# Middle mixture of experts: the down products run one expert further behind the gate and up products

### Which function is being tuned?

```
x = layernorm(x)                              # 8192 tokens, 256 features
scores = sigmoid(x @ gate_w.T)                # 8 experts
cw = weights of the 4 best experts out of the 2 best groups, normalised, times 2.5
for each of 8 experts and one shared expert:
    y_e = (silu(x @ Wg[e]) * (x @ Wu[e])) @ Wd[e]      # 256 -> 128 -> 256
out = shared + sum over e of cw[:, e] * y_e
```

### Which lines change?

PE runs one expert further ahead: step e is now `down(e)`, `gate_up(e + 3)`. DVE's step becomes `accumulate(e - 1)`, `h_lo_sub(e + 1)`, `times_up(e + 2)`; ACT's becomes `h_hi_copy(e + 1)`, `silu(e + 2)`. Indexes past 8 go to the next sequence. Before the loop, expert 0's high and low parts and expert 1's silu and product are made in advance, and PE makes three experts' gate and up products. Buffers, semaphores, the steps of the next sequence's preparation and SP's and POOL's queues stay.

```diff
-    AHEAD = 2
+    AHEAD = 3
...
             silu(0, 0, 0)
+            h_hi_copy(0, 0, 0)
+            silu(0, 0, 1)
 
             def body(it, par):
                 for e in range(E):
-                    h_hi_copy(it, par, e)
-                    if e + 1 < E:
-                        silu(it, par, e + 1)
-                    elif not last_step(it):
-                        silu(it + 1, 1 - par, 0)
+                    for stage, later in ((h_hi_copy, e + 1), (silu, e + 2)):
+                        if later < E:
+                            stage(it, par, later)
+                        elif not last_step(it):
+                            stage(it + 1, 1 - par, later - E)
...
             times_up(0, 0, 0)
+            h_lo_sub(0, 0, 0)
+            times_up(0, 0, 1)
 
             def body(it, par):
                 order.step(it)
                 for e in range(E):
-                    h_lo_sub(it, par, e)
                     if e:
                         accumulate(it, par, e - 1)
-                    if e + 1 < E:
-                        times_up(it, par, e + 1)
-                    elif not last_step(it):
-                        times_up(it + 1, 1 - par, 0)
+                    for stage, later in ((h_lo_sub, e + 1), (times_up, e + 2)):
+                        if later < E:
+                            stage(it, par, later)
+                        elif not last_step(it):
+                            stage(it + 1, 1 - par, later - E)
```

### What did one profiled run look like?

How to read it: one execution, slowest core, us unless ns; L and a number is a source line. 1 busy time by engine, 2 the same in 40 slices (tenths; PEclk the granted TensorE clock), 3 DMA queues, 4 the chain that set the end, 5 groups by cost and what they waited for, 6 DMA issues and landing times. The chain is left out here.

```text
span 4828.2 us, 147864 instructions
## 1 busy us (share of the span) xinstructions
PE 4069.7 (84%) x60532; PEld 3223.2 (67%) x60628; DVE 3098.1 (64%) x7362; ACT 2455.8 (51%) x5553; POOL 2304.5 (48%) x2383
## 2 busy tenths in 40 slices
PE   3888888888888986888888589999999988999669
PEld 2676777677667775777777366666666666666568
DVE  3777777767677775677767555555555555555357
ACT  3555555555454542333323366666666666666436
POOL 4666566666665640000000355555555555555365
PEclk8999999999999998999999799999999999999759
DMA  2222222221222111000000100000000000000134
GB/s 84 54 49 60 63 48 51 65 60 47 51 69 50 46 43 49 27 18 26 18 27 13 61 10 10 10 10 10 10 10 10 10 18 10 10 10 6 62 133 139
DMA packets 152814, 188.09 MB, mean 39 GB/s; under 512 B 28254, under 2 KB 113377, under 8 KB 150753
## 3 DMA queue, kind: packets, MB, share of 16 engines
q1 hardware_dynamic: 145680, 162.05, 12.4%
q0 software_dynamic: 6480, 16.92, 1.0%
HBM read 68.48 MB, written 44.19 MB: 23 GB/s over the span
## 5 line engine op out<-in xcount | busy, mean ns | idle before, releaser
L1575 POOL TENSOR_TENSOR c_prob<-c_prob,c_inv 128x512 f32<-128x512 f32 (+1 forms) x512 | 477.3, 946 | 608.7 <-DVE c_inv L1844 599.1
L1658 ACT ACTIVATE c_prob<-c_s_ps,c_nmax 128x256 f32<-128x256 f32 (+1 forms) x1024 | 457.8, 462 | 228.7 <-DVE c_nmax L1839 226.7
L1839 DVE TENSOR_REDUCE c_nmax<-c_s_ps 128x2 f32<-128x512 f32 (+1 forms) x512 | 316.9, 620 | 272.6 <-PE c_s_ps L2048 268.3
L848 POOL TENSOR_TENSOR a_swap<-a_swap,a_sin 128x512 f32<-128x512 f32 x128 | 201.1, 1571 | 542.1 <-DMA a_swap<-a_raw 542.1
L2060 PE MATMUL c_t_ps<-c_ident,c_prob 128*128 128x128 f32 x1792 | 289.7, 278 | 76.5 <-POOL c_prob L1575 71.3
L212 POOL TENSOR_TENSOR b_var<-b_mv,b_eps 128x4 f32<-128x4 f32 x16 | 8.5, 532 | 693.0 <-DVE b_mv L304 692.9
L2060 PEld LDWEIGHTS c_t_ps<-c_ident,c_prob 128*128 128x128 f32 x1792 | 207.4, 141 | 177.8 <-POOL c_prob L1575 127.6
L889 ACT COPY a_raw<-a_w_ps 128x512 f32<-128x512 f32 x256 | 150.1, 586 | 339.8 <-PE a_w_ps L74 339.5
L1669 ACT COPY c_pT<-c_t_ps 128x512 f32<-128x512 f32 (+1 forms) x512 | 281.4, 550 | 57.2 <-PE c_ab_ps L2080 48.7
L1170 PE MATMUL a_w_ps<-a_mem,a_sT 64*32 64x65 f32 x14848 | 217.4, 226 | 95.9 <-issue 92.4
L2048 PE MATMUL c_s_ps<-c_k,c_q 128*128 128x512 f32 (+1 forms) x512 | 271.5, 530 | 5.2 <-ACT c_prob L1658 5.2
(11 more groups left out here) (405 smaller groups left out, 13686.5 us busy)
## 6 DMA issues: line engine op xcount, KB each, us to landing
a_swap<-a_raw SPq DMA_DIRECT2D x1024, 64.0 KB
d_xb<-sorted_rows SPq DMA_DIRECT2D x71, 130.0 KB
a_x_ln<-x SPq DMA_DIRECT2D x128, 64.0 KB, 2.1
a_acc<-x SPq DMA_DIRECT2D x64, 128.0 KB
after_attn<-a_acc SPq DMA_DIRECT2D x64, 128.0 KB, 2.4
b_x_in<-after_attn SPq DMA_DIRECT2D x16, 512.0 KB, 4.5
after_ffn<-b_acc SPq DMA_DIRECT2D x16, 512.0 KB, 3.2
c_x_in<-after_ffn SPq DMA_DIRECT2D x16, 512.0 KB, 4.6
```

Of the source, the lines that this page charges most:

```text
L848: nc.gpsimd.tensor_tensor(q_sw, q_sw, table(sin), ALU.mult)
L1575: nc.gpsimd.tensor_tensor(p, p, inv[:, n % 4].unsqueeze(2).to_broadcast([P, 2, KB])[:, :, keys_of(i)], ALU.mult).then_inc(norm_ready, 1)
L1658: last = nc.scalar.activation(prob[:, n % 4, h, keys_of(i)], s_ps[:, n % 2, h, keys_of(i)], ACT.Exp, bias=nmax[:, n % 4, h:h + 1], accum_o ...
L1839: nc.vector.tensor_reduce(nmax[:, n % 4], s_ps[:, n % 2, :, keys_of(i)], AX.X, ALU.max, negate=True).then_inc(max_ready, 1)
```

### What were the times without the change?

| | |
|---|---|
| median of 3 runs | 4868.71 us |
| the profiled execution | 4830.12 us, of which span 4828.2 us |
| PE, PEld, DVE, ACT, POOL busy | 84%, 67%, 64%, 51%, 48% of the span |
| granted TensorE clock, mean | 0.950 of full speed |
| first mixture (PE's first gate product to the last store) | 1880 to 2655 us |

### Faster or slower?

| | median (runs) | lowest to highest |
|---|---|---|
| before | 4869.67 us (4) | 4868.36 to 4871.19 |
| changed | 4834.14 us (4) | 4823.41 to 4839.88 |

A forecast was written before the change was run, and what follows sets the result against it. PE is the fullest engine, 679 of the first mixture's 775 us, stopping where `down` waits mostly for `accumulate`. Gains 9.2 + 9.2 + 8.1 + 1 = 27.4 us taken from 4868.7 give 4841 us, range 4822 to 4856.

The forecast's parts named there:

- all 44 waits: PE's waits before `down` for `accumulate` in the first mixture: they stay, shortened by one low part, 0.58 to 0.61 us.
- The sum for the mixture: All gains in the first mixture: two places at 15 × 0.61, one at 14 × 0.58, ends 1, together 27.4 us.
- steps 5 and 7: `down` waiting for `accumulate` behind the next sequence's preparation: the low part leaves the loop, 0.61 us each, 9.2 us per step.
- step 1: `down` waiting for `accumulate(0)` behind last accumulate, store, load and statistics: the low part goes, 14 × 0.58 = 8.1 us.
- the turns: Where DVE's loop turns: six waits of PE for the low part, 7.3 us, go, but are worth nothing.
- The way from step 5 to 7: Time between these two steps' `down` on PE: 10.25 us before, 9.64 after, just above nothing spare in DVE's 9.65.
- the lookahead itself: The greater distances on ACT and the rest of PE: all costed at nothing.
- The clock: PE's clock falls after 8 of the 14 waits for `accumulate(0)`, losing at most 16.8 us: no change taken.
- a possible gain: Rival: shorter waits away from turns leave the clock at 2.4 GHz, 16.8 us gained, 4824 us; chance 0.10.
- the 96 us without PE work: First mixture, 775 us with 679 us of PE work: the rest is all a new order could win.
- The median: Timed runs lay 38.6 us above the profiled execution; carried over unchanged, 4802.7 profiled becomes 4841 us.

The follow-up runs named there:

- e3: The changed kernel with the low part of expert e+1 put back ahead of `accumulate(e-1)`, lookahead of three kept: 4876.34 us, 0.9991 of before.
- e4: The changed kernel with the load of the sequence after the next issued ahead of the store: 4791.30 us, 0.9809 of before.
- e5: The changed kernel with `accumulate(e)` moved to step e, ahead of the preparation, loads as before: 4762.48 us, 0.9841 of before.
- e8: e6 with the router's weights moved ahead of `accumulate(8)` instead of behind it: 4750.37 us, 0.9801 of before.
- e6: The changed kernel with both `accumulate` ahead of the preparation and the load ahead of the store: 4751.99 us, 0.9797 of before.

### Why was the prediction right, step by step?

The mechanism was right, and e3 shows it: `y_ps` with one buffer kept all 44 waits, and one low part left each. The sum for the mixture, 27.4 us, was measured as 27.7 and 27.4. That it came out this close is partly luck, for two terms miss in opposite directions: steps 5 and 7 gave 1.8 to 2.0 us less than forecast, step 1 and the turns 0.7 to 2.8 us more. The terms, from the single waits of each profile:

- *Steps 5 and 7.* Forecast 0.61 us less a wait; the 30 waits went from 1.49 to 0.95 us on the mean. That makes 16.3 us in all where 18.3 were forecast. The rows above (0.93 and 0.94) are of another sequence than the earlier trace rows, where 1.04 and 0.85 were forecast, and the waits at step 5 differ from sequence to sequence (1.38 to 1.69 us before). Part of the miss is, as far as the rows tell, the 0.21 us that `accumulate` now waits for the last instruction of the preparation (14 times at each step). The way from step 5 to 7 is 2021.95 - 2012.24 = 9.71 us, forecast 9.64.
- *Step 1.* Forecast 0.58 us less a wait. The loop itself became 10.12 - 9.57 = 0.55 us shorter, but the eight waits away from turns went from 3.14 to 2.31 us, some 0.8 less. e3 divides this: with the low part put back these eight are 2.89 us, so 0.58 us are the low part and about 0.25 the lookahead itself, which the prediction put at nothing.
- *Turns.* The wait for the low part went, as said. That this is worth nothing by itself is shown by e3 too: there PE waits for no low part either, and the waits behind turns are 3.70 us on the mean, where the two waits of before made 3.66 together. In the changed kernel they are 2.94. The waits at step 1 and at the turns together became 10.9 us shorter in the first pair of profiles and 8.8 in the second, where 8.1 were forecast.
- *The clock.* Forecast no change, with falls behind 8 of 14 waits. Ten of fourteen fall now, nine windows at 0.79 and one at 0.57:

```profile
2179.70:2187.70 8.00, 6.96 (x46) 6.35 (x47) 7.68 (x23) 2.40 (x4) 1.21 (x2) 1.00 0.00 1
2226.60:2234.60 8.00, 7.01 (x25) 6.06 (x26) 6.25 (x20) 0.62 (x1) 1.21 (x2) 0.57 0.00 0
...
2463.30:2471.30 8.00, 7.00 (x35) 6.05 (x36) 6.57 (x21) 1.29 (x3) 1.21 (x2) 0.79 0.00 1
```

By the same reckoning that is 9 × 1.68 + 3.44 = 18.6 us, 1.8 more than before. My reason for a possible gain, that waits of 2.7 us would spare the clock, was wrong: the last row follows a wait of 2.32 us. The Trainium skill (TensorE: Matmul & The Clock Gate, HAM oscillation) has the stream restart cold after every wait in a kernel whose bursts of matmuls are shorter than the DMA waits between them. The prediction read it without that condition. Here some 47 us lie between two step 1 waits, and the trace shows a fall at 10 of 14, and none in e4, where the longest wait at steps 5 and 7 is about 1 us. The clock also shows that the 96 us without PE work were not all that a new order could win: in e4 the falls are gone, and PE's busy time itself is 659 us, where the earlier trace rows have 679.
- *The median.* The forecast was 4841 and the measured time 4834 us. Carrying the difference between profile and median over was right for the mixture and blind to the rest, which moves by 59 us between executions of one program: the changed profile took 4834.0 us and not the 4802.7 that the prediction gave it. So the median says little about the sum; the mixture tests it.

### What carries over to other kernels?

In this kernel running an engine further ahead helped only where it took work out of the loop that PE waited for: so write down the loop that closes on the scarce buffer (here one `y_ps`), and count which instructions a new order takes out of it. Lookahead is then a means: it was worth 27 us with one instruction taken out, about 4 without, and some 50 more once `accumulate` passed the preparation (e5). Before that, look at a queue in which a load stands behind a store it doesn't depend on: one exchanged pair was worth 55 us with either lookahead.

### What did the runs show that I had not expected?

A turn of DVE's hardware loop cost 1.3 to 1.9 us where four long accumulates ended the body (before, changed, e8), and 3.9 to 4.8 us where five short chained instructions did (e5, e6). Moving these ahead of the accumulates brought it back from 3.95 to 1.7 us, with nothing else changed (e8 against e6). Why the order matters no run shows by itself: that the turn is covered by what is still executing is my reading. And a name in the list of waits can mislead: in e8 the same wait stands under a `down` that DVE did not need.

In the changed kernel the clock fell behind waits of 2.17, 2.32 and 2.33 us and not behind others of 2.33 to 2.40; what tells them apart stays open.
